# y's scratch by blocks of 8 channels and by image: one store a chunk, four loads a channel block

## The diff under test

The scratch of y gets the shape [128 blocks of 8 channels, 64 images, 8 channels, 196 positions]. A chunk is then stored by one DMA in which each partition (a half and an image) writes 8 x 196 numbers in one run. A group's 512 tokens touch three or four images, so each load of y is cut at the borders of images, and the longest part halved until there are four. The places differ from group to group, so SyncE's loop over groups is written out.

```diff
+YC = CC // 2
@@ convolve, SyncE
             def store_y(n, par):
-                for h in range(2):
-                    dst = env.y_dram.rearrange("(n h q) (b p) -> n h b q p", h=2, q=HQ, p=POS)[bass.ds(n, 1), h]
-                    sp.dma_start(dst.rearrange("o b q p -> (o b) q p"), y[par][h * IMAGES:(h + 1) * IMAGES]).then_inc(y_stored[par], 16)
+                dst = env.y_dram.rearrange("(n h) b q p -> n (h b) (q p)", h=2)[bass.ds(n, 1)]
+                sp.dma_start(dst.rearrange("o r f -> (o r) f"), y[par].rearrange("p q n -> p (q n)")).then_inc(y_stored[par], 16)
@@ convolve, ScalarE
-                    act.wait_ge(y_stored[par], 32 * (TPV * j + TPV // 2 * s + tt // 2))
+                    act.wait_ge(y_stored[par], 16 * (TPV * j + TPV // 2 * s + tt // 2))
@@ groups
+        Y_PARTS = 4
+        def image_parts(g, nt):
+            first, end = g * G, g * G + nt * P
+            cuts = [0] + [POS * b - first for b in range(IMAGES) if first < POS * b < end] + [nt * P]
+            parts = list(zip(cuts[:-1], cuts[1:]))
+            while len(parts) < Y_PARTS:
+                a, b = max(parts, key=lambda q: q[1] - q[0])
+                parts.remove((a, b))
+                parts += [(a, (a + b) // 2), ((a + b) // 2, b)]
+            return sorted(parts)
@@ groups, SyncE
             def load_y(g, m, nt):
-                sp.dma_start(y[:, m % YR, 0:nt * P], env.y_dram[m * P:(m + 1) * P, bass.ds(g * G, nt * P)]).then_inc(y_loaded[m % YR], 16)
+                rows = slice(m * P // YC, (m + 1) * P // YC)
+                for a, b in image_parts(g, nt):
+                    image, pos = divmod(g * G + a, POS)
+                    src = env.y_dram[rows, image, :, pos:pos + b - a]
+                    sp.dma_start(y[:, m % YR, a:b], src).then_inc(y_loaded[m % YR], 16)
...
-            iterations(sp, step)
+            for g in range(GROUPS + 2):
+                step(g, tiles(g), tiles(g - 1), tiles(g - 2), tiles(g + 1), g)
@@ groups, VectorE
-                        dve.wait_ge(y_loaded[m % YR], 16 * (DC // YR * g + m // YR + 1))
+                        dve.wait_ge(y_loaded[m % YR], 16 * Y_PARTS * (DC // YR * g + m // YR + 1))
@@ metaformer
-    env.y_dram = nc.dram_tensor("y_scratch", [D, TOKENS], F32).ap()
+    env.y_dram = nc.dram_tensor("y_scratch", [D // YC, IMAGES, YC, POS], F32).ap()
```

More of the change, by code:

```diff
@@ L723, in _ @@
             for s in range(2):
-                sp.wait_ge(y_stored[s], 16 * CHUNKS)
+                sp.wait_ge(y_stored[s], 16 * CHUNKS // 2)
         @block.vector
```

## What the kernel has to compute

```python
v = silu(x @ Wv + bv)                       # 12544 x 1024
u = silu(x @ Wu + bu)
a = rel_mlp(...)                            # a 27 x 27 kernel for each of 1024 channels
y = irfft2(rfft2(v) * rfft2(t))[:14, :14]   # for each channel and image: a 14 x 14 convolution with a
x = x + (u * y) @ Wo + bo                   # u, v of the layer norm of x
t = tokens(x)
x = t + ffn(layernorm(t))                   # Haar, gelu MLP on the low band, inverse Haar
```

## Where the time went without the edit

| | |
|---|---|
| time, median of 3 (lowest, highest) | 3117.34 us (3115.7, 3123.27) |
| the profiled execution: own time, span | 3120.13 us, 3118.3 us |
| PE busy | 2862.5 us (92%) |
| DVE busy | 1948.0 us (62%) |
| ACT busy | 999.0 us (32%) |
| DMA | 385.07 MB in 294,996 packets, 123 GB/s |
| y_scratch<-yB, 128 stores of 392 KB | 6.9 us to landing (median) |
| y<-y_scratch, 192 loads of 256 KB | 5.0 us to landing (median) |

### Its profile

One profiled execution on the slowest core, in us unless ns is written; L12 is line 12 of the kernel. 1 busy time (PEld: TensorE's weight loads), 2 busy tenths in 40 slices (PEclk: granted clock), 3 DMA queues, 4 the chain that ended last, 5 costly groups with the idle time before them and its releaser, 6 DMA issues.

```text
span 3118.3 us, 50606 instructions
## 1 busy us (share of the span) xinstructions
PE 2862.5 (92%) x17050; PEld 2435.9 (78%) x17050; DVE 1948.0 (62%) x3798; ACT 999.0 (32%) x1901; POOL 346.6 (11%) x303
## 2 busy tenths in 40 slices
PE   8999989999677777879999999999999999999998
PEld 6777877777566666767888888888888888888888
DVE  3466555565565656666666677666666776666674
ACT  5233333333111121232333333334333333333333
POOL 2021011010100000001111111111111111111110
PEclk9999999999888888989999999999999999999997
DMA  3344554655899999861212212211122212211220
GB/s 128 147 159 169 178 185 172 195 186 184 167 221 216 211 211 219 210 218 61 68 68 99 76 67 75 86 67 67 67 78 94 71 67 91 71 67 67 67 68 21
DMA packets 294996, 385.07 MB, mean 123 GB/s; under 512 B 21357, under 2 KB 191085, under 8 KB 294134
## 3 DMA queue, kind: packets, MB, share of 16 engines
q1 hardware_dynamic: 254774, 287.79, 33.5%
q10 hardware_dynamic: 40128, 96.02, 8.8%
HBM read 221.20 MB, written 162.53 MB: 123 GB/s over the span
## 4 chain that ended last, share of the span: by engine, by line
PE 40%; DVE 11%; issue 3%; POOL 1%; ACT 1%; DMA 1%; DVEq 0%; ACTq 0%; POOLq 0%
PE work L980 20%; PE acc L980 11%; PE ffn L980 9%; DVE zh L1217 3%; DVE u L1214 2%; DVE s L1163 2%; DVE r L1159 2%; POOL s L949 1%; DVE zl L1219 1%; ACT u L1101 1%; PE ffn L1005 0%; DMA x<-w_scratch 0%; DVE r L1165 0%; DMA x<-in_L_conv_Wo 0%; DMA x<-in_fc_wT 0%
## 5 line engine op out<-in xcount | busy, mean ns | idle before, releaser
L737 DVE STREAM_TRANSPOSE T<-A 128x672 f32<-128x672 f32 x448 | 346.9, 842 | 207.7 <-DMA A<-rel_kernel 194.1
L1101 ACT ACTIVATE u<-work,bu 128x512 f32<-128x512 f32 (+1 forms) x200 | 136.1, 681 | 842.3 <-PE work L980 839.9
L1249 DVE TENSOR_TENSOR hl<-hf,hh 128x256 fp32r<-128x256 f32 (+1 forms) x400 | 168.2, 421 | 326.1 <-ACT hh L1121 326.1
L980 PE MATMUL work<-xth,wu_hi 128*128 128x512 f32 (+1 forms) x800 | 314.0, 393 | 13.1 <-DVE xtl L1146 13.1
L980 PE MATMUL acc<-wo_hi,zh 128*128 128x512 f32 x784 | 314.3, 401 | 10.4 <-DVE zl L1219 10.4
L571 PE MATMUL psVA<-wv_hi,xthA 128*128 128x512 f32 x784 | 321.7, 410 | 0.0
L571 PE MATMUL psVA<-wv_lo,xthA 128*128 128x512 f32 x784 | 313.3, 400 | 0.0
L980 PE MATMUL work<-xtl,wu_hi 128*128 128x512 f32 (+1 forms) x800 | 313.1, 391 | 0.0
L980 PE MATMUL work<-xth,wu_lo 128*128 128x512 f32 (+1 forms) x800 | 313.1, 391 | 0.0
L571 PE MATMUL psVA<-wv_hi,xtlA 128*128 128x512 f32 x784 | 312.8, 399 | 0.0
L980 PE MATMUL acc<-wo_hi,zl 128*128 128x512 f32 x784 | 310.0, 395 | 0.0
(11 more groups left out here) (133 smaller groups left out, 5704.7 us busy)
## 6 DMA issues: line engine op xcount, KB each, us to landing
v_scratch<-vA ACTq DMA_DIRECT2D x98, 512.0 KB, 2.6
y_scratch<-yB SPq DMA_DIRECT2D x128, 392.0 KB, 6.9
y<-y_scratch SPq DMA_DIRECT2D x192, 256.0 KB, 5.0
xA<-in_x SPq DMA_DIRECT2D x98, 256.0 KB, 2.7
xt_scratch<-xtA ACTq DMA_DIRECT2D x98, 256.0 KB, 2.0
xt<-xt_scratch SPq DMA_DIRECT2D x24, 1024.0 KB, 7.0
x<-in_x SPq DMA_DIRECT2D x24, 1024.0 KB, 4.9
out<-r SPq DMA_DIRECT2D x24, 1024.0 KB, 5.0
```

The source lines that it names most:

```text
L737: tr = nc.vector.transpose(turned[:, :, jj], windows)
L980: mm = nc.tensor.matmul(out, a[p], b[q], start=(first and i == 0), stop=(last and i == 2))
L1101: nc.scalar.activation(u[:, m % 2, 0:n], work[m % 2][:, 0:n], ACT.Silu, bias=bu[:, m:m + 1]).then_inc(u_ready, 1)
L1249: nc.vector.tensor_tensor(hl[:, m % HR, 0:pairs], hf[:, m % 2, 0:pairs], hh[:, m % HR, 0:pairs].bitcast(F32), ALU.subtract).then_inc(hl_re ...
```

## Measured

The edit cost 0.7% of the run time.

| | before | changed |
|---|---|---|
| time, median | 3123.65 us (9 runs, 3115.7 to 3139.28) | 3148.49 us (9 runs, 3139.58 to 3156.8) |
| ratio, 95% interval | | 1.007 (1.0052 to 1.0089) |
| span of the profiled execution | 3118.3 us | 3148.0 us |
| convolution, first transpose to last copy into yB | 550.5 us | 577.5 us |
| from there to the end | 1768.4 us | 1767.4 us |

The change costs 0.7%. Of the 29.7 us between the spans 27.0 lie in the convolution and 3.7 ahead of it, where the runs scatter by 10 us whatever the kernel (the first transpose starts at 799.4 us before, at 803.1 us after, and at 809.2 us in a run whose code is the same up to there); the groups' stage, with four times the loads of y and SyncE's straight program, takes what it took.

A forecast was written before the change was run, and what follows sets the result against it. The prediction took the DMA engines to bound the convolution, with share 1.00 over 900 to 1180 us. It summed 3,117 - 70 (cheaper store) + 3 (start of groups) = 3,050 us, range 3,005 to 3,088, faster 0.91.

The forecast's parts named there:

- the straight line through two queues' mean packets: Convolution's DMA: 46 ns for 606 bytes and 99 ns for 1,638 give 55 ns for 784; y's store costs about 227 us.
- that v and A would then land earlier: Convolution: about 74 us less DMA time shortens ScalarE's store wait; stage nears TensorE's 416 us without reaching it, gaining 70 us.
- The sum: Whole kernel: 3,117 - 70 for the convolution + 3 for the groups' start = 3,050 us.
- The groups' loads of y in four parts and SyncE's written-out program: Groups' stage: dearer loads, up to 350 us of 16 engines where about 155 were, hidden by the four-deep ring; SyncE's issues hidden too.
- The way to the slower side that the prediction named: Groups: part loads and SyncE's straight program make y late, 4 us in each of 25, about 3,145 us; slower 0.05.
- The 3 us for the start of the groups' stage: Start of the groups' stage: an allowance of 3 us added to the time, the rest of the added work being hidden.

## Looking back

### Why the prediction was wrong

**The limit was named rightly.** The prediction said that in the convolution the DMA engines are the limit and that VectorE waits for A. The DMA share from 900 to 1180 us is 1.00 before and after, and VectorE's wait for A, 194.1 us before, went with the time in the runs: 211.3 us as changed, 151.7 us with the store cut in two halves (3110.25 us), 243.7 us when v's loads were reordered as well (3175.36 us).

**The store did become cheaper.** It was to save about 74 us of the 16 DMA engines, from 227 to 153. The trace's packets say 191.0 to 138.0 us: 53 us saved. Both ends were too high by the straight line through two queues' mean packets, and the saving was right in kind and 40% too large.

**The step that failed: that v and A would then land earlier.** The sum took the price of v's packets as fixed. It is not. The convolution's loads of v, whose code the change leaves alone, went from 48.1 to 57.2 ns a packet, 267.3 to 318.2 us of 16 engines, and A's from 70.0 to 77.2 us; A landed 6.6 us after its issue (median) for 5.4 before. That is 58 us given back for 53 us won, and the convolution, from its first transpose to its last copy into yB, went from 550.5 to 577.5 us in place of falling by 70 us.

**Main cause.** Before, a chunk's y was stored by two DMAs, one for partitions 0 to 63 and one for 64 to 127. The change makes it one DMA over all 128. Losing that cut, and not the packets' length, the new order or the loads in parts, made the kernel slower: with the new scratch and its 6,272 byte packets, but the store cut in two halves again, the kernel took 3110.25 us, a ratio of 0.9909 (0.9883 to 0.9936) to before, against 1.007 as changed; v's packets were back at 46.7 ns. Cut in two by channel, all 128 partitions each, it stayed at 3150.6 us (1.0053); cut in even and odd partitions, at 3143.83 us (1.0031). So it is not the number of stores either, and for the most part not the number of partitions in one, but that a store has one half of them. This holds for long packets: with packets of 784 bytes in a scratch padded to rows of 800 bytes, one store gave 1.0169 and two halves 1.0127, with intervals that overlap.

**How a store sets the price of a load is in part open.** One load of v writes 14 neighbouring partitions, and seven such loads follow each other. Three things are measured. With 7/8 of y's store taken away v's packets still took 60.5 ns, the engines stayed at 9 tenths and mostly moved 97 to 160 GB/s, and the stage was 528.1 us, for 526.0 us with all of y stored in two halves. So y's packets in the way are not what makes v slow. With v's rows 4,608 bytes apart in memory for 4,096 nothing got better (3150.04 us). And on the kernel with the two halves the mere order of the seven partition blocks (0, 2, 1, 3, 4, 6, 5 for 0 to 6) took v's packets from 46.7 to 63.1 ns and the kernel from a ratio of 0.9909 to 1.0178. So the seven loads overlap in time, and what they cost depends on which of them follow each other. The likely side is that of the partitions, but the order also changes which rows of memory are read together, and that was not told apart.

Why a store in halves makes v cheap is not shown. The idea behind the last runs was that a store over all 128 partitions serves the engines evenly (y's packets 269.5 ns in the mean, even and odd 262.1), so that they come back to one load of v together, while a store of one half (319.8 ns in the mean, up to 486 ns at the ninetieth percentile beside a median of 239) pulls them apart. The trace does not name the engine of a packet, but it has small packets of 4 bytes at the ends: 5,336 on this queue in the changed kernel, which is 14 for each of 308 loads of v and 16 for each of 64 stores, as if 14 engines shared a load. If the engines worked on one load at a time, the 14 ends of a load would come in a bunch. They do not in any kernel: within a set of seven loads, by the times at which the loads' semaphore rose, 14 ends in a row take about the whole time from one 14 to the next (1.1 times before, 1.1 as changed, 1.1 with the two halves, 1.0 with v's other order). So in the changed kernel too the engines are spread over more than one load; whether the halves pull them a little further apart this view does not tell.

The Trainium skill, page SBUF — State Buffer, section "Door 1: The DMA port swizzle", says that partitions 0 to 15 lie on 4 of 16 ports, and that 0 to 63 reach no more ports than 0 to 31, which is 8; it gives some 27.2 GB/s a port. By that an estimate for one load of v alone is 4 x 27.2 = 109 GB/s; the trace is near it, with 94 to 119 GB/s in 12 of the first 21 slices (1.6 us each) between the stores' peaks of the changed kernel, A's packets among them, and never less. The same section puts blocks 0 and 2, 1 and 3, 4 and 6 on the same ports, and the run in the order 0, 2, 1, 3, 4, 6, 5 fits that, with 63.1 ns. The section "Can I just issue two DMAs to hit both halves?" of the same page reports that two DMAs at once, one at partition 0 and one at 64, gave only 6% over a single one. Here, in a queue with other transfers, two half stores in place of one took y from 138.0 to 163.7 us, which is worse, and the kernel was still faster, through v.

**Why the loss is larger than the packets' sum.** DMA work grew by 5 us only (528.3 to 533.4), the stage by 27. By the shares of the two stages the engines were busy 0.97 x 550.5 = 534 us before and 0.94 x 577.5 = 543 us after, and idle 17 and 35 us. With the two halves they were busy 0.94 x 526.0 = 494 us and idle 32: of 40 us of DMA work saved (528.3 to 488.3) the stage gained 24.5 us. A cheaper store is partly lost as idle time, as y is also stored in chunks that load no v, where the DMA engines are not the limit. The last eight chunks are such a stretch (first before, then changed):

```profile
1292.90:1349.90 57.00, 50.79 (x556) 47.35 (x552) 43.26 (x56) 16.34 (x36) 0.00 (x0) 0.94 0.65 160
```

```profile
1327.00:1380.60 53.60, 48.90 (x556) 46.47 (x552) 43.02 (x56) 17.00 (x36) 0.00 (x0) 0.97 0.45 162
```

The DMA share falls from 0.65 to 0.45, some 20 us of idle time before and 29 after, and the stretch gets 3.4 us shorter, TensorE being busy nearly throughout. The prediction took nearly every microsecond of DMA work for one of time.

**What was hidden as predicted.** The groups' loads of y in four parts and SyncE's written-out program: alone on the kernel before they gave a ratio of 0.9993 (0.997 to 1.0016), and from the last copy into yB to the end the changed kernel took 1767.4 us, for 1768.4. The way to the slower side that the prediction named was this one, and it was the wrong one (4 us in each of 25 groups would also have made 3,150 us, not 3,145). The 3 us for the start of the groups' stage did not show.

**Open.** The loss is largest in the first chunks: from one issue of A to the one 8 chunks later the kernel before took 69.2, 70.2, 72.0, 72.0 us, the changed one 81.8, 80.4, 72.2, 72.9 us, so some 23 of the 27 us lie in the first 16 of 64 chunks. Why it then fades was not tried. Nor was it told apart why short packets in the padded scratch are dear (3178.28 us in halves), nor what a store of one half does to the engines that makes v's packets cheap.

### What to carry to other kernels

Where the DMA engines are the limit, the price of a transfer depends on what its neighbours in the queue leave the engines to do: here one store over all 128 partitions cost less DMA time than two halves (138.0 us against 163.7), and made the loads beside it, which write 14 neighbouring partitions each, dearer by 59 us (259.5 to 318.2). Reprice every transfer in the stretch, not only the one that is changed, and look at the rate between the peaks. The order of loads with few partitions is worth a test: here loads that followed each other at 16 partitions' distance were cheap, and an order with three pairs at 32 partitions' distance cost 2.7%. Far apart is not the same as out of each other's way.

### What the runs showed of the hardware that was not expected

- The order of seven loads with the same bytes and places moved v's packets from 46.7 to 63.1 ns and the kernel from 3110.25 us (ratio 0.9909) to 3175.36 us (1.0178).
- A store in lower and upper halves takes more DMA time than one in even and odd partitions (163.7 us of 16 engines against 134.2) and makes the stage shorter (526.0 us against 568.2).
- Taking away 7/8 of y's bytes (45 MB) gave the same length of the stage (528.1 us) as cutting the whole store in two halves (526.0 us).
- Packets of 784 bytes at 800 byte steps took 52.7 ns where those in the old scratch took 46.6.
- A load of v leaves 14 end packets of 4 bytes and a store 16, so a load of 14 partitions seems to use 14 of the 16 DMA engines.
